# Product stage of a graph network: halves of the columns swapped, far blocks turned inside the loop, output stored by sets

## The edit

The half of the columns with the borders goes first, the other half second. At the start of the second half the border columns are turned (`borders`), and in its third step they are spread into its accumulators (`spread`), so that its 28 node blocks, the near ones, need no border matmuls later. The 21 far blocks, which are in the first half, are turned and given their borders in three sets, which are items behind the fifth, seventh and ninth step of the second half. `pick` is made whole, ahead of the loop. After the loop the near blocks alone are turned, in sets of four, after copies that ScalarE and VectorE share; the output is stored set by set. The node table is loaded ahead of the store of the mean, and `x` and `fc` are loaded at the fifth step.

```diff
+NEAR = FIRST * CHUNK // P
+FAR_SETS = [(lo, min(lo + 8, NB)) for lo in range(NEAR, NB, 8)]
+NEAR_SETS = [(lo, min(lo + 4, NEAR)) for lo in range(0, NEAR, 4)]
...
-        pick = s.sb("pick", [P, 2, RUNS, 8 * P])
+        pick = s.sb("pick", [P, RUNS, NPAD])
...
-        steps = [(half, i) for half in range(2) for i in range(NB)]
+        steps = [(half, i) for half in (1, 0) for i in range(NB)]
         width = lambda half, c: min(CHUNK, WCOL - (half * FIRST + c) * CHUNK)
         order = lambda half: [c for u in range(UPS[half]) for c in (u, u + UPS[half]) if c < CHUNKS_IN[half]]
-        items = [(q, half, i, c) for q, (half, i) in enumerate(steps) for c in order(half)]
-        ends = [CHUNKS_IN[0] * min(q + 1, NB) + CHUNKS_IN[1] * max(q + 1 - NB, 0) for q in range(len(steps))]
+        turns = {NB + 4 + 2 * g: blocks for g, blocks in enumerate(FAR_SETS)}
+        items, ends = [], []
+        for q, (half, i) in enumerate(steps):
+            items += [(q, half, i, c, None) for c in order(half)]
+            ends.append(len(items))
+            if q in turns:
+                items.append((q, half, i, None, turns[q]))
+        turned_at = [t + 1 for t, item in enumerate(items) if item[4]]
...
+            sp.dma_start(node[:, 0:NB, :], by_lane(d["table"])).then_inc(node_in, 16)
             sp.dma_start(by_node(d["mean"]), m.x[:, :, :]).then_inc(x_out, 16)
-            sp.dma_start(node[:, 0:NB, :], by_lane(d["table"])).then_inc(node_in, 16)
...
-                if q == 0:
+                if q == DBUFS:
                     sp.wait_ge(x_out, 16)
                     sp.dma_start(x[:, :, :], by_lane(d["mean"])).then_inc(x_in, 16)
-            sp.wait_ge(x_ready, G)
-            sp.dma_start(d["out"][0:N // P * P, :].rearrange("(b p) w -> p b w", p=P), x[:, 0:N // P, :]).then_inc(out_done, 16)
-            sp.dma_start(d["out"][N // P * P:N, :], x[0:N % P, N // P, :]).then_inc(out_done, 16)
-            sp.wait_ge(out_done, 32)
+                    sp.wait_ge(fc_clear, 1)
+                    for part in range(2):
+                        sp.dma_start(fc[part * D:(part + 1) * D, part, :], d["fc_t"]).then_inc(fc_in, 16)
+            for (lo, hi), count in zip(FAR_SETS, turned_at):
+                sp.wait_ge(prod_ready, count)
+                store(lo, hi)
+            for g in range(0, G, 2):
+                sp.wait_ge(x_ready, min(g + 2, G))
+                store(NEAR_SETS[g][0], NEAR_SETS[min(g + 1, G - 1)][1])
+            sp.wait_ge(out_done, 16 * (len(FAR_SETS) + 1 + -(-G // 2)))
...
+                if blocks:
+                    lo, hi = blocks
+                    for b in range(lo, hi):
+                        out = ps_s[:, t % SBANKS, (b - lo) * D:(b - lo + 1) * D]
+                        turned(out, b, lambda part: fc[:, part, :], False)
+                        for r in range(RUNS):
+                            last = nc.tensor.matmul(out, pick[:, r, b * P:(b + 1) * P], border[:, 1, r, :], start=False, stop=r == RUNS - 1)
+                    last.then_inc(pairs_t, 1)
+                    return
...
+            def borders():
+                pe.wait_ge(fc_in, 32)
+                pe.wait_ge(wide_clear, 1)
+                for r in range(RUNS):
+                    turned(acc[:, SBANKS - 1, r * D:(r + 1) * D], NB + r, lambda part: m.ident[:, part * D:(part + 1) * D], True)
+                    last = turned(acc[:, SBANKS - 1, (RUNS + r) * D:(RUNS + r + 1) * D], NB + r, lambda part: fc[:, part, :], True)
+                last.then_inc(border_t, 1)
+            def spread():
+                pe.wait_ge(pick_ready, 1)
+                for u in range(UPS[0]):
+                    for r in range(RUNS):
+                        for c in (u, u + UPS[0]):
+                            if c < CHUNKS_IN[0]:
+                                part = c // UPS[0]
+                                nc.tensor.matmul(acc[part * D:(part + 1) * D, u, :], border[:, 0, r, :], pick[:, r, c * CHUNK:(c + 1) * CHUNK], start=False, stop=False)
...
-            pe.wait_ge(fc_in, 32)
-            pe.wait_ge(wide_clear, 1)
-            pe.wait_ge(wide_ready, sum(UPS))
-            for r in range(RUNS):
-                last = turned(ps_s[:, SBANKS - 1, r * D:(r + 1) * D], NB + r, True)
-            last.then_inc(border_t, 1)
-            pe.wait_ge(border_ready, 1)
-            for g, (lo, hi) in enumerate(SETS):
-                pe.wait_ge(pick_ready, g + 1)
+            for g, (lo, hi) in enumerate(NEAR_SETS):
+                bank = g % UPS[0]
+                pe.wait_ge(wide_dve if bank % 2 else wide_ready, bank // 2 + 1 + (0 if bank % 2 else UPS[1]))
                 for b in range(lo, hi):
-                    out = (acc if g < SBANKS else ps_s)[:, g % SBANKS, (b - lo) * D:(b - lo + 1) * D]
-                    turned(out, b, False)
-                    for r in range(RUNS):
-                        last = nc.tensor.matmul(out, pick[:, g % 2, r, (b - lo) * P:(b - lo + 1) * P], border[:, r, :], start=False, stop=r == RUNS - 1)
+                    last = turned(near(g)[:, (b - lo) * D:(b - lo + 1) * D], b, lambda part: fc[:, part, :], True)
                 last.then_inc(node_t, 1)
...
+            act.wait_ge(added, ends[NB - 1])
+            for u in range(UPS[1]):
+                keep(nc.scalar.copy, 1, u).then_inc(wide_ready, 1)
             act.wait_ge(border_t, 1)
-            nc.scalar.copy(border[:, :, :], ps_s[:, SBANKS - 1, 0:RUNS * D].rearrange("p (r w) -> p r w", w=D)).then_inc(border_ready, 1)
+            nc.scalar.copy(border[:, :, :, :], acc[:, SBANKS - 1, 0:2 * RUNS * D].rearrange("p (a r w) -> p a r w", a=2, w=D)).then_inc(border_ready, 1)
+            act.wait_ge(added, len(items))
+            for u in range(0, UPS[0], 2):
+                keep(nc.scalar.copy, 0, u).then_inc(wide_ready, 1)
...
+            dve.wait_ge(ids_made, 1)
+            for r in range(RUNS):
+                for lo, hi in SETS:
+                    last = nc.vector.tensor_scalar(pick[:, r, lo * P:hi * P], ids[:, 0:(hi - lo) * P], m.run_end[:, r:r + 1], -float(lo * P), ALU.subtract, ALU.is_equal)
+            last.then_inc(pick_ready, 1)
+            for t, (q, half, i, c, blocks) in enumerate(items):
+                if blocks:
+                    lo, hi = blocks
+                    dve.wait_ge(x_in, 16)
+                    dve.wait_ge(pairs_t, t + 1)
+                    nc.vector.tensor_tensor(x[:, lo:hi, :], x[:, lo:hi, :], ps_s[:, t % SBANKS, 0:(hi - lo) * D].rearrange("p (b w) -> p b w", w=D), ALU.add).then_inc(prod_ready, 1)
+                    continue
...
-            choose(0)
-            for g, (lo, hi) in enumerate(SETS):
-                if g + 1 < G:
-                    choose(g + 1)
+            dve.wait_ge(added, len(items))
+            for u in range(1, UPS[0], 2):
+                keep(nc.vector.tensor_copy, 0, u).then_inc(wide_dve, 1)
+            for g, (lo, hi) in enumerate(NEAR_SETS):
                 dve.wait_ge(node_t, g + 1)
-                y = (acc if g < SBANKS else ps_s)[:, g % SBANKS, 0:(hi - lo) * D].rearrange("p (b w) -> p b w", w=D)
+                y = near(g)[:, 0:(hi - lo) * D].rearrange("p (b w) -> p b w", w=D)
                 nc.vector.tensor_tensor(x[:, lo:hi, :], x[:, lo:hi, :], y, ALU.add).then_inc(x_ready, 1)
 
 
```

More of the change, by code:

```diff
@@ L1777, in phase_dot @@
         ids = s.sb("ids", [P, 8 * P])
-        pick = s.sb("pick", [P, 2, RUNS, 8 * P])
+        pick = s.sb("pick", [P, RUNS, NPAD])
         run_i = s.sb("run_i", [P, RUNS], I32)
-        border = s.sb("border", [P, RUNS, D])
+        border = s.sb("border", [P, 2, RUNS, D])
         acc = s.ps("acc", [P, SBANKS, CHUNK])
@@ L1783, in phase_dot @@
         fc_clear, fc_in, x_out, x_in, node_in, run_ready, border_in, ids_made = (s.sem(n) for n in ("fc_clear", "fc_in", "x_out", "x_in", "node_in", "run_ready", "border_in", "ids_made"))
-        chan_t, chan_ready, pairs_t, prod_ready, added, wide_clear, wide_ready = (s.sem(n) for n in ("chan_t", "chan_ready", "pairs_t", "prod_ready", "added", "wide_clear", "wide_ready"))
+        chan_t, chan_ready, pairs_t, prod_ready, added, wide_clear, wide_ready, wide_dve = (s.sem(n) for n in ("chan_t", "chan_ready", "pairs_t", "prod_ready", "added", "wide_clear", "wide_ready", "wide_dve"))
         border_t, border_ready, pick_ready, node_t, x_ready, out_done = (s.sem(n) for n in ("border_t", "border_ready", "pick_ready", "node_t", "x_ready", "out_done"))
@@ L1789, in phase_dot @@
         by_node = lambda t: t.rearrange("(p b) w -> p b w", b=NB)
-        steps = [(half, i) for half in range(2) for i in range(NB)]
+        steps = [(half, i) for half in (1, 0) for i in range(NB)]
         width = lambda half, c: min(CHUNK, WCOL - (half * FIRST + c) * CHUNK)
         order = lambda half: [c for u in range(UPS[half]) for c in (u, u + UPS[half]) if c < CHUNKS_IN[half]]
-        items = [(q, half, i, c) for q, (half, i) in enumerate(steps) for c in order(half)]
```

(85 more changed lines are left out.)

## The program it belongs to

```python
def _L3_gnn_ref(feat, edge_src, edge_dst, fc_weight):
    h_src = feat[edge_src]
    h_dst = feat[edge_dst]
    a = jnp.sum(h_src * h_dst, axis=-1, keepdims=True)
    m = h_src * a
    neigh = jax.ops.segment_sum(m, edge_dst, num_segments=feat.shape[0])
    return neigh @ fc_weight.T
...
    h = jnp.maximum(_layernorm(x, axis=-1), 0.0)
    x = x + _L3_gnn_ref(h, src, dst, L3_gnn_fc_weight)
    return x
```

## Baseline

| | |
|---|---|
| median of three executions | 8215.89 us (8214.93 to 8238.06) |
| the profiled execution, its time | 8238.96 us |
| its span | 8237.1 us |
| product stage in it | from about 7449 us to the end |
| PE busy over the whole span | 4458.7 us (54%) |
| DVE busy over the whole span | 4737.7 us (58%) |
| mean granted TensorE clock | 0.648 |

### Profiler output for the unedited kernel

One profiled execution on the slowest core, in us unless ns is written; L12 is line 12 of the kernel. 1 busy time (PEld: TensorE's weight loads), 2 busy tenths in 40 slices (PEclk: granted clock), 3 DMA queues, 4 the chain that ended last, 5 costly groups with the idle time before them and its releaser, 6 DMA issues. The chain is left out here.

```text
span 8237.1 us, 83800 instructions
## 1 busy us (share of the span) xinstructions
PE 4458.7 (54%) x22318; PEld 2844.4 (35%) x22318; DVE 4737.7 (58%) x8617; ACT 787.8 (10%) x2276; POOL 4949.0 (60%) x5013
## 2 busy tenths in 40 slices
PE   2166666666666666241001999734444444437999
PEld 2155454454444444230000544422222222222224
DVE  6699999999999999678800000123333333335554
ACT  1011111111111111010000000001111111100000
POOL 6777777777777777777775000177777777760000
PEclk9555555555555555555555999756666666658998
DMA  9633333333333333300002988433433334334332
GB/s 326 232 97 101 96 101 97 96 101 96 99 99 97 101 96 100 96 1 0 0 0 71 385 313 316 150 101 105 106 104 105 105 104 107 104 74 132 120 116 74
DMA packets 463688, 973.09 MB, mean 118 GB/s; under 512 B 161870, under 2 KB 246854, under 8 KB 443199
## 3 DMA queue, kind: packets, MB, share of 16 engines
q1 hardware_dynamic: 299184, 831.57, 28.0%
q0 software_dynamic: 160848, 118.47, 9.4%
q10 hardware_dynamic: 3496, 21.03, 0.8%
HBM read 597.56 MB, written 373.05 MB: 118 GB/s over the span
## 5 line engine op out<-in xcount | busy, mean ns | idle before, releaser
L125 POOL DMA_INDIRECT adj<-gr_value,gr_cell x1568 | 1556.9, 993 | 491.8 <-issue 481.0
L754 POOL DMA_INDIRECT ga_rows<-table,all_src x1568 | 1532.5, 977 | 491.6 <-issue 470.0
L1258 POOL DMA_INDIRECT em_rows<-table,em_index x1568 | 1479.3, 943 | 486.7 <-issue 456.3
L120 DVE TENSOR_SCALAR_CACHE_REDUCE gr_same<-gr_key,gr_query 128x784 bf16<-128x784 f32 (+31 forms) x1568 | 1186.1, 822 | 1.7 <-issue 1.3
L1343 PE MATMUL li_acc<-li_adj,li_parts 128*64 128x512 f16 (+1 forms) x5733 | 674.7, 372 | 783.0 <-DMA li_adj<-adj 761.5
L1694 DVE TENSOR_TENSOR_SCAN em_run<-em_flags,em_run,em_ps_m 128x512 f32<-128x512 bf16 x196 | 250.9, 1280 | 1336.3 <-PE em_ps_m L1675 1336.3
L1242 PE MATMUL ga_ps_r<-all_ident,ga_scaled 128*128 128x128 f32 x2352 | 582.9, 419 | 763.0 <-DVE ga_run L932 763.0
L1242 PE MATMUL em_ps_r<-all_ident,em_rows 128*128 128x128 f32 x784 | 218.6, 434 | 1116.9 <-DMA em_rows<-table,em_index 1116.9
L932 DVE TENSOR_TENSOR_SCAN ga_run<-ga_keep,ga_entry,ga_ps_r 128x512 f32<-128x512 bf16 x588 | 729.7, 1271 | 70.5 <-DVE ga_entry_d L927 38.1
L1242 PEld LDWEIGHTS ga_ps_r<-all_ident,ga_scaled 128*128 128x128 f32 x2352 | 473.1, 223 | 852.1 <-issue 835.8
L1242 PE MATMUL ga_ps_b<-all_ident,ga_run 128*128 128x128 f32 x2352 | 584.3, 398 | 300.9 <-ACT ga_back L817 300.9
(11 more groups left out here) (351 smaller groups left out, 6367.8 us busy)
## 6 DMA issues: line engine op xcount, KB each, us to landing
li_adj<-adj SPq DMA_DIRECT2D x147, 1632.0 KB, 8.9
sums_heads<-ga_back SPq DMA_DIRECT2D x196, 800.0 KB, 3.6
adj<-gr_zero SPq DMA_DIRECT2D x102, 784.0 KB, 4.7
filled<-gr_zero SPq DMA_DIRECT2D x196, 256.0 KB
em_fill<-filled SPq DMA_DIRECT2D x196, 256.0 KB, 3.5
em_flags<-flags SPq DMA_DIRECT2D x392, 128.0 KB, 3.5
sums<-em_back SPq DMA_DIRECT2D x196, 256.0 KB, 2.1
dt_adj<-adj SPq DMA_DIRECT2D x49, 896.0 KB, 4.7
```

What stands on the lines that cost most here:

```text
L120: return nc.vector.tensor_scalar(self.same[:, slot, 0:upto], self.key[:, run, 0:upto], self.query[:, run, at], 0.0, ALU.is_equal, ALU.add, ...
L125: return pool.indirect_dma_start(d["adj"], bass.IndirectOffsetOnAxis(self.cell[:, run, e:e + 1], 0), self.value[:, run, e:e + 1], None)
L754: pool.indirect_dma_start(rows[:, b, u * TW:(u + 1) * TW], None, d["table0"], bass.IndirectOffsetOnAxis(m.src[:, c * U + u:c * U + u + 1], ...
L1258: pool.indirect_dma_start(rows[:, b, slot(u) * D:(slot(u) + 1) * D], None, table, bass.IndirectOffsetOnAxis(index[:, b, u:u + 1], 0)).then ...
```

## A guess before measuring

TensorE, always busy at full clock in the product stage's loop, was taken to set the time by its matmuls; 58 saved behind the loop - 21 added in it + 4 at the start = 41 us, giving 8175 us, range 8158 to 8197.

## On the chip

Change in run time: -0.45%.

| | before | after |
|---|---|---|
| median | 8238.06 us (8214.93 to 8243.73, 7 executions) | 8197.12 us (8192.13 to 8200.13, 7 executions) |
| the profiled execution | 8238.96 us | 8199.56 us |
| its span | 8237.1 us | 8197.8 us |
| product stage in it, from its first transfer | 7449.46 to 8237.1: 787.6 us | 7457.37 to 8197.8: 740.4 us |
| start to the first scores | 27.7 us | 24.6 us |

The ratio of after to before is 0.9955, with a 95% interval of 0.9942 to 0.9968: 26 to 48 us faster. The three executions of the table ahead of the prediction are among the seven of before; with four more the median moved from 8215.89 to 8238.06, since the times of before lie in two groups (8214.93 to 8215.89, and 8238.06 to 8243.73). Those of after lie in one.

What follows compares the result with a forecast made beforehand.

Steps and rivals of the forecast that it cites:

- 58 behind the loop: Behind the loop: 76.5 us from first copy to the end shrink to about 18.5, saving 58.
- 21 in it: In the loop: spreading borders 7 us, far blocks 13, border matmuls 1, waits 1, one unpaired slot fewer gives 1 back.
- 4 at the start: Start of the product stage: first transposes wait 7450.00 to 7463.57 for the node table; issuing it first takes 4 us off.
- the near matmuls: Behind the loop after the change: 28 matmuls stay, 12 us at the low-clock rate of 0.42 us each.
- The last store: End of the kernel: a small last store, some 4 us.
- Turning and spreading the borders: In the loop: spreading is 14 unpaired matmuls, 8 slots when column parts overlap, 7 us; border matmuls at the turn add 1.
- the 63 small matmuls of the far blocks: In the loop: 21 far blocks, at the full clock taken as half of 0.42 us each, 13 us.
- a risk that these matmuls would pull the clock down in the loop: In the loop: at 0.50 the 63 matmuls cost 13 us more; with a few slow steps after, about 8195 us.
- The prediction's 2.07 us: In the loop: stated as the cost of two paired products, beside 0.85 us for an unpaired matmul of 512 columns.

## Afterwards

### Why the prediction missed

The forecast was 8175 us, in a range of 8158 to 8197, and 8197.12 came. The changed kernel is faster by about 41 us by the medians (8238.06 to 8197.12), and the main cause lies behind the loop: there the stage took 76.5 us before and takes 10.9 now. The largest part of these 65.6 us, about 30, is TensorE's clock. In the kernel before, TensorE paused 1.8 us at the end of the loop while three banks were copied; after that its 147 small matmuls ran at a granted clock of 0.50 (1.2 GHz), 0.42 us each, 63 us in all. When two unused matmuls were put into that pause and nothing else was changed, the clock stayed at 1.00 (2.4 GHz), a matmul took 0.22 us, the way from the first copy to the end went from 76.5 to 46.65 us, and the stage from 787.6 to 760.65 us. The changed kernel shares the copies between two engines and starts on the first bank, so it pauses 0.7 us; when that was made 2.1 us again, its 28 matmuls fell to 0.50, and the way from the copies to the end went from 10.9 to 17.5 us. The other large part behind the loop is that 28 small matmuls are left there instead of 147, 26 us at 0.22 us each, but the loop grew by 21.5 us in exchange. Storing the output by sets gave another 7.3 us.

- **The direction and the size of the gain.** Faster by 41 us was forecast, and 41 us by the medians came; by the ratio it is 26 to 48 us. That the figures agree is luck. The terms measured in the profiles add up to 47.2 us (65.6 - 21.5 + 3.1), the stage began 7.9 us later by scatter, and the times of the kernel before lie in two groups, so its median depends on how many executions fell into each.
- **The time itself: the step that failed is the last one, in which the net saving of 41 us (58 behind the loop, less 21 in it, plus 4 at the start) was taken from 8215.89 us to give 8175.** The saving had been read from a profile of 8238.96 us, in which the 147 matmuls ran at the low clock, and 8215.89 was the median of three executions. Over all runs the kernel before was timed 45 times: 10 times it took 8210.7 to 8215.9 us, 35 times 8236.2 to 8253.1, never anything between. Two of the first three were in the lower group. It is 25 to 30 us ahead of the upper one, as the kernel with the filled pause is (8218.11 against 8244.69 us). So most likely the clock held behind the loop in those executions, and about 30 of the 58 us were already saved in them. No trace of one was taken, and that part is argued, not shown. The granted clock over the whole execution, on record for 38 of the 45, points the same way: 0.649 on average in 7 of the lower group and 0.646 in 31 of the upper, though single executions overlap. Against some 8213 us the changed kernel's 8197 are 16 us less, and not 41. Taken from the 8238.96 us of the profiled execution, the same sum gives 8198 us.
- **The clock behind the loop.** The prediction saw the low clock there, took it as given and did not ask what had brought it down. So the near matmuls (the 28 blocks that are still turned behind the loop) were costed at the low clock, 12 us; they took 6.5 us at the full clock. With that the term was 58 us forecast and 65.6 measured. The last store was costed well: 3.3 us for 4. With the whole output stored at once the stage was 7.3 us longer.
- **In the loop: 21 us forecast, 21.5 measured.** Turning and spreading the borders took 1.1 and about 7 us, the 63 small matmuls of the far blocks (the 21 that are turned inside the loop) 0.22 us each, 14 us. The prediction also named a risk that these matmuls would pull the clock down in the loop, with a time of about 8195 us. The time came close to that, but not for that reason: a far set ran at 1.00. The prediction's 2.07 us is the cost of a pair's scores and products together, since the two products alone take 1.08; the sum doesn't use it. And the sum hid that this move gains nothing in itself. With the three far sets put behind the loop the stage took 738.8 us, against 740.4 with them inside it: a small matmul costs 0.22 us in either place, as long as the clock holds.
- **The start: 4 us forecast, 3.1 measured.** The wait for the node table shrank from 13.57 to 10.6 us once its load was issued ahead of the store of the mean.
- **Outside the change.** The stage began at 7457.4 us instead of 7449.5. A second profile of the unchanged kernel began it at 7457.95 us and spent 787.65 us in it, so this is scatter of the earlier stages and no effect of the change.

The filled pause took 29.8 us off behind the loop and 27 off the stage, since in that profile the stage was 1.2 us longer up to the first scores, and 1.6 us longer in the loop, where the clock fell for about 4 us behind another pause. Against that kernel the changed kernel's stage is 20 us shorter (760.65 to 740.4). The stores by sets are 7.3 of them, and the way to the first scores is 4.3 us shorter than in that profile. Of the other 8.6 us the fall in the loop is 1.6; the rest lies among the border matmuls that the near blocks no longer need (56 of 0.22 us, 12.4 us, against about 7 us of spreading) and the shorter chain of copies; these were not taken apart.

The Trainium skill, in TensorE: Matmul & The Clock Gate, section "What's actually happening", says that the low clock is the default and activity releases it, and gives two levels, 1.2 and 2.4 GHz. The rows agree on the levels: stretches well inside a level read 0.50 or 1.00, and values between them stand only where a stretch holds the switch. On the release they agree in part: wide products behind the pause in the middle of the loop brought 1.00 back within 4 us, but in the kernel before 62 us of small matmuls without a gap did not, and there the measurement decides. The same section says that the moment of the switch depends on how the kernel's work falls against a period that runs freely. That fits the two groups of times of one kernel, and the same pause passed at 1.00 in two traces and followed by 0.50 in a third; no run here shows the period itself.

### What to carry to other kernels

Before a saving that was read from a trace is subtracted, look at where the profiled execution lies among the times: take the saving from its time, or find out what splits the times into groups, since the split may be the very term that the change removes. Look at the granted clock where a stage ends in a burst of small matmuls: there a short pause for a copy was followed by double the time for everything behind it, and filling it with idle work or splitting the copy over two engines may be worth more than moving the work. Compare such a change by its own stage when the earlier stages scatter by 10 us.

### What the runs showed of the hardware

- A pause of 1.8 to 2.1 us followed by small matmuls (128x64, float32, a weight load for each) was followed by a fall of the clock from 1.00 to 0.50 in all three traces that have it. In the kernel before, two small matmuls and a second gap of 0.35 us came ahead of the low clock.
- A pause of 2.18 us in the middle of the loop, followed by wide products, left the clock at 1.00 in two traces and was followed by 0.50 in the third, with the same code up to there. So what follows a pause doesn't decide alone whether the clock falls.
- What follows went with how long it stayed down: with wide products it was back at 1.00 within 4 us and cost 1.6 us; in the 62 us of dense small matmuls of the kernel before it never rose again, which cost about 30 us. Why small matmuls did not bring it back is open.
- A pause of 0.7 us followed by small matmuls left the clock at 1.00, and so did 33 us of small matmuls behind a pause that was filled, with one gap of 0.36 us near their start. Small matmuls alone did not bring the clock down here.
- At this length it did not come out the same way each time, as far as the times tell: the kernel before took 8210.7 to 8215.9 us in 10 of 45 executions and 8236.2 or more in the others, and the kernel with the filled pause took 8207.8 to 8223.4 us in 10 of 11 and 8245.11 in one.
